# First context rows loaded whole and turned on TensorE, with Wkv in three transfers, in a perceiver layer kernel

### What does this kernel compute?

```python
x = x + xattn(layernorm(x), ctx, Wq, bq, Wkv, bkv, Wproj, bproj)   # x 8x64x512, ctx 8x1601x512
x = x + attn(layernorm(x), WQ, WK, WV_down, WV_up)                 # 16 heads of 64
x = x + ffn(layernorm(x), Wg, bg, W1, b1, W2, b2)                  # 8 experts, 2 chosen, gelu

def xattn(x, ctx, Wq, bq, Wkv, bkv, Wproj, bproj):
    q = (x @ Wq + bq).reshape(B, N, H, hd).transpose(0, 2, 1, 3)   # H 16, hd 32
    kv = (ctx @ Wkv + bkv).reshape(B, K, 2, H, hd).transpose(2, 0, 3, 1, 4)
    k, v = (kv[0], kv[1])
    attn = softmax(einsum('bhnd,bhkd->bhnk', q * hd ** -0.5, k))
    out = einsum('bhnk,bhkd->bhnd', attn, v).transpose(0, 2, 1, 3).reshape(B, N, D)
    return out @ Wproj + bproj
```

### Which lines change?

The first four tiles of context rows are loaded whole, 2 KB for each row, in one transfer (`raw_rows`, in the place of `raw0`). TensorE turns them: for slice k the columns k, k+4, k+8, ... of a tile are multiplied with the identity into a PSUM bank, four times for the four tiles. So partition p of slice k holds column 4p+k. ScalarE's cast and VectorE's subtraction read that bank instead of `cT_raw`, and the four VectorE turns of the first part go. `Wkv` gets the matching arrangement (partition p holds rows 4p to 4p+3); it comes in three transfers, all on the sync queue: the K half for slices 0 and 1, the K half for slices 2 and 3, and the V half. `bkc` comes behind them. All other parts of the context are loaded and turned by VectorE as before, in whose block turn only the column chosen is changed to k, k+4, ... The banks that turn x move on by one in their rotation.

```diff
--- before.py
+++ after.py
@@ -192,6 +192,7 @@
             at += 2 * size
             cT_hi[s] = late(f"cT_hi{s}", [P, KC, (4 - s) * P], FR)
             cT_lo[s] = late(f"cT_lo{s}", [P, KC, (4 - s) * P], FR)
+        raw_rows = sb(at, "raw_rows", [P, 4, D])
         raw = [late(f"raw{s}", [P, (4 - s) * GROUPS, P]) for s in range(2)]
 
         prep = area(EARLY, 62016)
@@ -344,15 +345,13 @@
 
             def raw_count(b, c, s):
 
-                return b * 128 + (64, 128)[c] if s == 0 else b * 144 + (64, 144)[c]
-
-            wkv = Wkv.rearrange("(g k j) n -> g j k n", g=GROUPS, j=BLOCK)
-
-            def load_wkv(eng, half):
+                return b * 128 + (16, 80)[c] if s == 0 else b * 144 + (64, 144)[c]
+
+            wkv = Wkv.rearrange("(p k) n -> p k n", k=KC)
+
+            def load_wkv(sp, part, ks, half):
                 cols = slice(D * half, D * half + D)
-                for g in range(GROUPS):
-                    eng.dma_start(Wkv_raw[g * BLOCK:(g + 1) * BLOCK, :, cols], wkv[g][:, :, cols]) \
-                        .then_inc(sem(f"wkv_in{half}"), 16)
+                sp.dma_start(Wkv_raw[:, ks, cols], wkv[:, ks, cols]).then_inc(sem(f"wkv_in{part}"), 16)
 
             def load_queries(sp, b, half):
                 pairs = slice(4 * half, 4 * half + 4)
@@ -374,9 +373,12 @@
 
             @block.sync
             def _(sp):
-                load_blocks(sp, 0, 0, 0)
+                first_rows = ctx_in[bass.ds(0, 1), 0:SUBS[0][0][1] * P, :].rearrange("a (t p) d -> p (a t) d", p=P)
+                sp.dma_start(raw_rows[:, :, :], first_rows).then_inc(sem("raw_in0"), 16)
+                load_wkv(sp, 0, slice(0, 2), 0)
+                load_wkv(sp, 1, slice(2, KC), 0)
+                load_wkv(sp, 2, slice(0, KC), 1)
                 sp.dma_start(bkc[:, :], bkv[0:D].rearrange("(j r) -> r j", r=64), allow_slow_non_contiguous=True).then_inc(sem("bk_in"), 16)
-                load_wkv(sp, 1)
                 sp.dma_start(x_tok[:, :, :], x_rows).then_inc(sem("x_in"), 16)
                 sp.dma_start(Wq_raw[:, :, :], Wq.rearrange("(k p) n -> p k n", p=P)).then_inc(sem("wq_in"), 16)
                 sp.dma_start(bqc[:, :], bq.rearrange("(m p) -> p m", p=P), allow_slow_non_contiguous=True).then_inc(sem("bq_in"), 16)
@@ -470,8 +472,6 @@
 
             @block.scalar
             def _(act):
-                load_wkv(act, 0)
-
                 def blocks_hi(n, c, s, k):
                     _, wide = sub_cols(c, s)
                     act.wait_ge(sem("ctx_turned"), n + 1)
@@ -493,21 +493,25 @@
                                              acc[0:M, :].rearrange("p (j r) -> p j r", r=64))
                     ins.then_inc(sem("kv_hi"), 1)
 
+                def first_rows_hi(k):
+                    act.wait_ge(sem("ctx_turned"), k + 1)
+                    nc.scalar.copy(cT_hi[0][:, k, :], first_turn_bank(k)).then_inc(sem("ctx_hi"), 1)
+
                 def first_kv_hi(n):
                     kv_hi(n, first_kv_bank(n), 0, n)
 
                 def wkv_hi(half, k):
                     cols = slice(D * half, D * half + D)
-                    act.wait_ge(sem(f"wkv_in{half}"), 16 * GROUPS)
+                    act.wait_ge(sem(f"wkv_in{2 if half else k // 2}"), 16)
                     nc.scalar.copy(Wkv_hi[:, k, cols], Wkv_raw[:, k, cols]).then_inc(sem("wkv_hi"), 1)
 
-                blocks_hi(0, 0, 0, 0)
-                blocks_hi(1, 0, 0, 1)
+                first_rows_hi(0)
+                first_rows_hi(1)
                 wkv_hi(0, 0)
                 wkv_hi(0, 1)
-                blocks_hi(2, 0, 0, 2)
+                first_rows_hi(2)
                 wkv_hi(0, 2)
-                blocks_hi(3, 0, 0, 3)
+                first_rows_hi(3)
                 wkv_hi(0, 3)
                 act.wait_ge(sem("bk_in"), 16)
                 first_kv_hi(0)
@@ -524,7 +528,7 @@
 
                 def x_hi(k):
                     act.wait_ge(sem("turned"), k + 1)
-                    nc.scalar.copy(xT_hi[:, k, :], first_turn_bank(k)).then_inc(sem("turn_hi"), 1)
+                    nc.scalar.copy(xT_hi[:, k, :], first_turn_bank(KC + k)).then_inc(sem("turn_hi"), 1)
 
                 first_kv_hi(4)
                 first_kv_hi(5)
@@ -603,7 +607,7 @@
                     valid, _ = sub_cols(c, s)
                     n = -(-valid // BLOCK)
                     nc.vector.transpose(cT_raw[s][:, k, 0:n * BLOCK].rearrange("p (n j) -> p n j", j=BLOCK),
-                                        raw[s][:, 0:n, k * BLOCK:(k + 1) * BLOCK]).then_inc(sem("ctx_turned"), 1)
+                                        raw[s][:, 0:n, k:P:KC]).then_inc(sem("ctx_turned"), 1)
 
                 def unit_blocks(b, c, i):
                     if i == 0:
@@ -640,10 +644,8 @@
                                             ALU.subtract).then_inc(sem("wkv_lo"), 1)
 
                 for k in range(KC):
-                    turn_blocks(0, 0, 0, k)
-                for k in range(KC):
                     dve.wait_ge(sem("ctx_hi"), k + 1)
-                    nc.vector.tensor_tensor(cT_lo[0][:, k, :], cT_raw[0][:, k, :], f32(cT_hi[0][:, k, :]),
+                    nc.vector.tensor_tensor(cT_lo[0][:, k, :], first_turn_bank(k), f32(cT_hi[0][:, k, :]),
                                             ALU.subtract).then_inc(sem("ctx_lo"), 1)
                 dve.wait_ge(sem("wkv_lo"), 2)
                 wkv_lo(0, 2)
@@ -657,7 +659,7 @@
 
                 def x_lo(k):
                     dve.wait_ge(sem("turn_hi"), k + 1)
-                    nc.vector.tensor_tensor(xT_lo[:, k, :], first_turn_bank(k), f32(xT_hi[:, k, :]), ALU.subtract) \
+                    nc.vector.tensor_tensor(xT_lo[:, k, :], first_turn_bank(KC + k), f32(xT_hi[:, k, :]), ALU.subtract) \
                         .then_inc(sem("turn_lo"), 1)
 
                 first_kv_lo(4)
@@ -779,13 +781,23 @@
 
                 pe.wait_ge(sem("ident_ready"), 2)
                 keep_busy(9, 7)
+                pe.wait_ge(sem("raw_in0"), 16)
+                for k in range(KC):
+                    if k == 3:
+                        pe.wait_ge(sem("ctx_lo"), 1)
+                    for i in range(SUBS[0][0][1]):
+                        ins = nc.tensor.matmul(first_turn_bank(k)[:, i * P:(i + 1) * P],
+                                               raw_rows[:, i, k:D:KC], ident[:, :],
+                                               is_transpose=True, start=True, stop=True)
+                    ins.then_inc(sem("ctx_turned"), 1)
+
                 def turn_x(k):
                     if k == 0:
                         pe.wait_ge(sem("ln_done"), 1)
                     if k >= 3:
                         pe.wait_ge(sem("turn_lo"), k - 2)
                     for t in range(TT):
-                        ins = nc.tensor.matmul(first_turn_bank(k)[:, t * P:(t + 1) * P],
+                        ins = nc.tensor.matmul(first_turn_bank(KC + k)[:, t * P:(t + 1) * P],
                                                x_tok[:, t, k * P:(k + 1) * P], ident[:, :],
                                                is_transpose=True, start=True, stop=True)
                     ins.then_inc(sem("turned"), 1)
```

### What does the profiler show before the change?

The page is one execution under the profiler, slowest core; times in us unless marked ns, Lnnn a source line. Parts: engine busy times, 40 slices in busy tenths (PEclk is TensorE's granted clock), DMA queues, the critical chain, the costliest instruction groups (busy, mean ns, idle before and its releaser), DMA issues.

```text
span 1359.3 us, 21693 instructions
## 1 busy us (share of the span) xinstructions
PE 1286.9 (95%) x7125; PEld 1116.1 (82%) x7126; DVE 932.6 (69%) x1501; ACT 762.8 (56%) x1338; POOL 250.5 (18%) x223
## 2 busy tenths in 40 slices
PE   5899999999999999999999999998899899999998
PEld 4778888889888888888888988887777778888886
DVE  3566677667666667667766766777598846488885
ACT  3555566556555556556655655555432626478872
POOL 3211111111111111111111111146543130000002
PEclk9999999999999999999999999999999999999999
DMA  9132121213113112212121211291538557399993
GB/s 201 55 75 48 36 47 23 46 25 56 31 35 62 31 27 46 46 35 46 23 52 22 54 31 35 46 216 44 115 115 301 166 189 235 118 336 347 350 346 101
DMA packets 166629, 143.11 MB, mean 105 GB/s; under 512 B 65920, under 2 KB 120608, under 8 KB 166576
## 3 DMA queue, kind: packets, MB, share of 16 engines
q1 hardware_dynamic: 164736, 137.38, 37.2%
q0 software_dynamic: 1280, 4.20, 0.9%
q10 hardware_dynamic: 576, 1.05, 0.4%
HBM read 122.71 MB, written 19.89 MB: 105 GB/s over the span
## 4 chain that ended last, share of the span: by engine, by line
PE 73%; DVE 13%; ACT 6%; issue 6%; DMA 1%; DVEq 0%; ACTq 0%; POOL 0%; SPq 0%
PE ps_scores L159 11%; PE ps_scores L161 11%; PE ps_scores L160 11%; PE ps_out L861 6%; PE ps_turn L849 5%; PE ps_scores L838 5%; ACT Ks L488 3%; PE ps_scores L2196 3%; PE ps_scores L2198 3%; DVE stat L694 3%; PE ps_scores L2197 3%; PE ps_out L2222 3%; PE ps_out L2224 3%; PE ps_out L2223 3%; DVE Ks L622 2%
## 5 line engine op out<-in xcount | busy, mean ns | idle before, releaser
L450 POOL TENSOR_TENSOR cT_lo<-cT_raw,cT_hi 128x384 fp32r<-128x384 f32 (+2 forms) x124 | 128.6, 1038 | 704.9 <-ACT cT_hi L478 704.9
L622 DVE SCALAR_TENSOR_TENSOR Ks<-ps_scores,bkc,Ks 64x384 fp32r<-64x384 f32 (+2 forms) x254 | 160.5, 632 | 122.7 <-ACT Ks L488 120.6
L159 PE MATMUL ps_scores<-cT_hi,Wkv_hi 128*128 128x384 f32 (+2 forms) x504 | 178.0, 353 | 1.7 <-DVE Ks L622 1.7
L576 ACT ACTIVATE Pr<-ps_scores,stat 128x705 f32<-128x705 f32 (+1 forms) x128 | 119.5, 934 | 104.2 <-DVE stat L694 104.2
L161 PE MATMUL ps_scores<-cT_hi,Wkv_lo 128*128 128x384 f32 (+2 forms) x504 | 172.6, 342 | 0.0
L160 PE MATMUL ps_scores<-cT_lo,Wkv_hi 128*128 128x384 f32 (+2 forms) x504 | 172.4, 342 | 0.0
L628 DVE TENSOR_TENSOR Vs<-ps_scores,Vs 128x512 fp32r<-128x512 f32 (+1 forms) x103 | 71.2, 691 | 144.5 <-ACT Vs L492 144.5
L159 PE MATMUL ps_scores<-Wkv_hi,cT_hi 128*128 128x512 f32 (+1 forms) x412 | 166.6, 404 | 3.1 <-DVE Ks L622 1.9
L161 PE MATMUL ps_scores<-Wkv_hi,cT_lo 128*128 128x512 f32 (+1 forms) x412 | 161.4, 392 | 0.0
L563 ACT CAST PT<-ps_turn 128x512 fp32r<-128x512 f32 (+2 forms) x256 | 110.2, 483 | 90.7 <-PE ps_turn L849 90.3
L160 PE MATMUL ps_scores<-Wkv_lo,cT_hi 128*128 128x512 f32 (+1 forms) x412 | 160.9, 391 | 0.0
(11 more groups left out here) (396 smaller groups left out, 2494.8 us busy)
## 6 DMA issues: line engine op xcount, KB each, us to landing
wu_raw<-in_L_ffn_W_dram SPq DMA_DIRECT2D x64, 1024.0 KB, 6.8
raw<-in_ctx_dram SPq DMA_DIRECT2D x64, 192.0 KB, 3.9
raw<-in_ctx_dram SPq DMA_DIRECT2D x32, 256.0 KB, 5.0
raw<-in_ctx_dram SPq DMA_DIRECT2D x32, 160.0 KB
sorted_x<-zeros SPq DMA_DIRECT2D x1, 4096.0 KB, 14.6
sorted_out<-zeros SPq DMA_DIRECT2D x1, 4096.0 KB, 24.7
o_heads<-U SPq DMA_DIRECT2D x56, 64.0 KB, 1.8
oA<-o_heads SPq DMA_DIRECT2D x8, 448.0 KB, 10.0
```

Source lines behind the costliest of these rows:

```text
L159: nc.tensor.matmul(out_ap, sh, mh, start=(i == 0), stop=False)
L450: nc.gpsimd.tensor_tensor(cT_lo[s][:, k, 0:wide], cT_raw[s][:, k, 0:wide], f32(cT_hi[s][:, k, 0:wide]), ALU.subtract).then_inc(sem("ctx_lo ...
L576: nc.scalar.activation(Pr[:, i % 2, 0:VALID[c]], S_cols(c, 0, VALID[c], 0 if ctx else i % 2), ACT.Exp, bias=stat[:, 0, c, i:i + 1], accum_ ...
L622: ins = nc.vector.scalar_tensor_tensor(out=Ks[c][64:128, j, o:o + wide], in0=acc[64 * h:64 * h + 64, 0:wide], scalar=bkc[:, j:j + 1], in1= ...
```

### How long did it take before?

| what | value |
|---|---|
| median of three runs | 1363.46 us |
| time of the profiled execution | 1361.08 us |
| span of the profiled execution | 1359.3 us |
| mean granted TensorE clock | 0.997 of full speed |
| TensorE busy | 1286.9 us (95%) |
| VectorE busy | 932.6 us (69%) |
| ScalarE busy | 762.8 us (56%) |
| GpSimd busy | 250.5 us (18%) |

### What did the forecast say?

It took the first 25 us to be bound by the context rows' transfer, then the splits; a first eviction about 9.8 us sooner, less 0.3 us for small waits, gave -9.5 us: 1354 us, range 1350.5 to 1359.0.

### Faster or slower?

The edit hardly moved the run time (+0.44%).

| | before | after |
|---|---|---|
| median, 18 runs each | 1363.78 us | 1369.19 us |
| lowest to highest | 1359.61 to 1367.30 us | 1366.37 to 1374.51 us |
| ratio, 95% interval | | 1.0044 [1.0033, 1.0055] |
| span of the profiled execution | 1359.3 us | 1364.9 us |
| mean granted clock, same execution | 0.997 | 0.990 |

What follows compares the result with a forecast made beforehand.

Steps and rivals of the forecast that it cites:

- The first context rows come sooner: Kernel start: 1 MB of rows goes first and alone in 2 KB runs, there at about 6.3 us instead of 14.53.
- The 171 GB/s: Start of the kernel before: rows and first half of Wkv, 2 MB in 12.25 us, on one transfer rate.
- The first K piece: Start: after TensorE's turns, casts and splits, last six products end near 15.3 us; first eviction about 9.8 us sooner.
- the feared case: Start: one queue at 171 GB/s, bkc lands near 31 us, first eviction 6 us later, 1369 us; slower given 0.04.
- Everything behind moves forward as a whole: After the first 25 us: later pieces, layernorm, query projection and loop move forward as one chain of engines.
- the 0.12 for the other outcomes: Whole kernel: chance 0.08 of a time within 0.2% and 0.04 of slower by over 0.2%.

### Why the prediction failed

**The first context rows come sooner: right.** It said that a single transfer of 1 MB in runs of 2 KB, alone at the head of the queue, would be there at 6.3 us instead of 14.5; it was there at 6.30 us. The 171 GB/s that it read off the kernel before counted the rows and the first half of `Wkv` only, though the second half was on its way too: all transfers moved 188 GB/s from 2.28 to 14.53 us. `Wq` came at 18.4 us, where 17 was said, and was first read at 25.9 us.

**The first K piece: right in its order, with two terms off.** It added up TensorE's turns, eight casts and the splits of `Wkv` to a first eviction 9.8 us sooner; it came 10.8 us sooner, at 14.27 instead of 25.10 us. The turn of the first slice, four products of TensorE, took 1.10 us, where 0.45 was taken from the turn of x. The other way, VectorE's last split ended at 13.00 us (13.3 was said), but the piece was done at 14.17 us and not at 15.3: 1.2 us behind the split instead of 2.0, as the products came every 0.24 us and not every 0.43 us as before. TensorE had stood idle for 13.1 us ahead of the piece before and for 1.0 us now. In a run with the start of before the granted clock read 0.50 where the products had the slow pace, so most of the 1.0 us by which the forecast was too careful is likely a clock that the sum did not reckon with.

The bias of K behind 3 MB of other loads, the feared case, was issued at 3.20 us and landed 9.3 us later, ahead of its use at 14.27 us. This case was given 1369 us, and 1369.19 us were measured: that is chance, as nothing of it happened.

**Everything behind moves forward as a whole: wrong, and this is the step that failed.** It held for the start alone: with the new start and VectorE's turns left on neighbouring columns the lead was 11.1 us at the end of the first batch element and 11.3 us at the end of the seventh. The prediction took the change to act on the first 25 us only. But the new arrangement of the columns has to hold for every part of the context that meets the same `Wkv`, and so the block turn that VectorE makes in the loop reads every fourth column now: `k:P:KC` in a helper that runs 124 more times, a line of the diff to which the sum gave no term. A turn of 512 elements went from 699 to 1092 ns, one of 384 from 564 to 852, one of 352 from 535 to 795. The two outer shapes give the price of an element: (699 - 535) / 160 = 1.03 ns with neighbouring columns, (1092 - 795) / 160 = 1.86 ns with steps of four elements (16 bytes). The Trainium skill's page "SBUF — State Buffer", section "Door 1: The DMA port swizzle", has SBUF lines of 16 bytes, which want two hits or more for each line, so that full speed ends where each fp32 element falls in another line; the trace agrees with that rule, as here each element is in a line of its own and costs 1.8 times as much. No run had another step, so that the lines are the reason is not shown.

**The main cause, with its numbers.** In the loop 16 longer turns put 5.1 us more on VectorE for each batch element, and an element grew from 110.27 to 112.60 us. The growth has two parts. With four products put into TensorE's longest wait, and the strided turns kept, an element took 111.02 us and the kernel 1361.01 us: so 0.75 us are the longer turns themselves, and 1.58 us are TensorE's clock. The 0.75 us are for the most part two waits of TensorE for VectorE's split of the probabilities, which grew from 1.67 to 1.98 us and from 0.72 to 1.00 us; most of the 5.1 us fell where TensorE had other work. Behind the longer of the two waits, in six elements of seven, the granted clock fell from full speed to half, 1.2 GHz, for 3.4 us; with that wait cut to 1.08 us it stayed full in all seven. The Trainium skill's page "TensorE: Matmul & The Clock Gate", section "Part 1: The HAM clock gate", says that the clock is gated by how busy TensorE has lately been, 1.2 GHz when idle and 2.4 GHz when busy; the fall from 1.00 to 0.50 right behind the idle stretch agrees.

That it is the turn, and not the earlier start, was shown from both sides. The strided turns alone, on the start of before, took 1379.06 us (16.3 us more than before) and 112.65 us an element with the same dips. The new start with turns of neighbouring columns took 110.24 us an element without any dip in the loop, and was 11.3 us ahead at the end of the loop (its total, 1384.22 us, says nothing, as other experts were chosen behind the loop and one tile of tokens more was worked through). And with neighbouring columns, but a second small turn ahead of each one in the loop, so that VectorE had 4.1 us more in an element, the kernel took 1376.66 us (15.8 us more than before) with dips in six elements of seven. So the time that the stride costs VectorE is enough for the loss; nothing else of the stride is needed.

The sum to the copy of the statistics at the end of the seventh batch element: the new start 11.1 us sooner at the end of the first (181.84 against 192.93 us, with neighbouring columns); strided turns until there 3.2 us (185.01 against 181.84); then six elements at 0.75 us and six at 1.58 us, 14.0 us; together 6.1 us later, 860.57 against 854.51 us. The spans differ by 5.6 us and the medians by 5.4.

**The chances.** 0.88 for faster stood on a stretch of 25 us that was right, and the 0.12 for the other outcomes had no reason in the changed line that runs all through the loop. Without the dips, with four products in the long wait, the kernel was as fast as before, 0.9991 [0.9979, 1.0004], since the longer turns take back most of the gain of the start.

**What stays open.** Why the long wait was not followed by a dip each time was not found. It had none in the first element of the changed kernel (1.98 us) and of the kernel with the strided turn alone, and none in the seventh with the longer turns without a stride (1.89 us; that element took 110.88 us instead of 112.51). A wait of 2.49 us in the last element was followed by a dip in the kernel before and by none in the changed one. So the length of the wait is not all that decides, and no length at which the dips begin is shown. The dips were read in one execution of each kernel; the mean granted clock of the other executions (0.989 to 0.999 for the kernel before, 0.984 to 0.991 for the changed one) does not say where they had theirs. The new start with neighbouring columns and the output of the reference was not timed. From 1363.8 us less the 11.1 us at the first copy it would be near 1353 us, which is an estimate.

### What carries over to other kernels?

Go through a diff line by line and count for each changed instruction how often it runs: a data arrangement chosen for the start binds every later user of the same weights, and here 0.26 to 0.39 us on each of 124 instructions cost more (16 us) than a start 11 us shorter gave. An engine that is busy for 69% of the time can still decide the end where the bottleneck waits for it in each round, so read its longest waits and not its share. Where TensorE has one wait of nearly 2 us in a loop, a few tenths more can cost the clock as well; four products that do no work, placed in that wait, gave 8.2 us back here (1369.2 to 1361.0).

### What did the runs show of the hardware?

VectorE's 32x32 turn of fp32 costs 1.03 ns for each element from neighbouring columns and 1.86 ns with every fourth column. In a loop full of matmuls TensorE's granted clock fell to half behind an idle stretch of as little as 1.87 us, for 3.4 us, which cost 1.58 us; it did so behind 18 of 21 waits of 1.87 to 1.98 us, behind none of 14 of 1.67 us and none of 7 of 1.08 us. The TensorE products of the first K piece, 512 columns each, came every 0.43 us at a granted clock of 0.50 (in the run with the second small turn), and every 0.24 us in the changed kernel at 1.00.
